# Low weight parts made through PSUM, expert ranks in pairs and an own bank, biases by chunks, 71 tiles, the last sum by eighths

### Which function is being tuned?

```python
x = x + xattn(layernorm(x), ctx)            # 16 heads, softmax(q k / scale) v, output projection and bias
x = x + top2_experts(layernorm(x))          # layer 0: silu((xW1+b1)*(xW2+b2)) W3 + b3, 408 hidden
x = x + xattn(layernorm(x), ctx)
x = x + top2_experts(layernorm(x))          # layer 1: (silu(xW1) * (xW2)) W3, 256 hidden
# combined with softmax gate values of the two chosen experts, normalized to sum 1
```

### What does the change do?

The picking groups of batches 12 to 15 become two pairs, and the steps of all groups are moved: scaling and first choice share a step, and the late pairs do the work before their ranks in one step. Groups whose ranks come at step 32 or later use an own PSUM bank with own semaphores. Scatters are given other steps. The output bias, which was added batch by batch into a buffer XB, is added to X in place, four batches at a time. The low parts of the expert weights, which VectorE subtracted in four pieces, are made as identity x weights minus identity x high parts in PSUM by TensorE and copied back by ScalarE, in sixteen pieces. The expert stages run 71 tiles. The last sum loads, weights and stores in eight parts, and VectorE adds the second result of a part after the first of the next one.

```diff
-PICKS = tuple(range(PICK * k, PICK * k + PICK) for k in range(4)) + (range(16, 18), range(18, 20), range(20, 22), range(22, 24), range(24, 26), range(26, 28), range(28, 30), range(30, 32))
+PICKS = tuple(range(PICK * k, PICK * k + PICK) for k in range(3)) + tuple(range(b, b + 2) for b in range(12, 32, 2))
...
+    TILES = SUBTILES - 1
...
+        negative = ctx.enter_context(nc.sbuf_tensor("negative", [P, P], F32R))
...
-            XB = isb("XB", [P, 2, LONG])
...
-            HIGH_AT, LOW_AT = (B + 1, B + 2, B + 3, B + 4), (B + 5, B + 6)
+            HIGH_AT, LOW_AT = (B + 1, B + 2, B + 3, B + 4), {B + 5: range(0, EXPERTS // 2), B + 6: range(EXPERTS // 2, 2 * EXPERTS)}
+            WEIGHTS = w_low.shape[3]
...
             def stage_steps(batches):
                 e = batches[-1]
-                if e < 20:
-                    return (e + 7, e + 8, e + 9, e + 10)
-                return {21: (28, 29, 29, 30), 23: (30, 31, 31, 32), 25: (32, 32, 33, 34), 27: (34, 34, 35, 36), 29: (36, 36, 37, 38),
-                        31: (38, 38, 38, 39)}[e]
+                late = {23: (30, 30, 31, 32), 25: (32, 32, 32, 33), 27: (34, 34, 34, 35), 29: (36, 36, 36, 37), 31: (37, 37, 37, 38)}
+                return late[e] if e in late else (e + 7, e + 7, e + 8, e + 9)
...
             def uses_x_bank(n):
                 rows = is_batch(n - 6) or reads_xt(n) is not None
-                ranks = len(groups_at(n, 3)) > 0
-                return int(rows) + int(ranks) if n > B else int(rows or ranks)
+                return int(rows or (n < B and len(groups_at(n, 3)) > 0))
 
             def x_count(n):
                 return sum(uses_x_bank(k) for k in range(n + 1))
 
+            LATE = [g for g, batches in enumerate(PICKS) if stage_steps(batches)[3] >= B]
+
             def made_at(n):
-                late = {25: (14, 15), 26: (16, 17), 28: (18, 19), 29: (20,), 30: (21,), 31: (22,), 32: (23,), 33: (24, 25), 35: (26, 27),
-                        37: (28, 29), 39: (30, 31)}
+                late = {23: (12, 13), 24: (14,), 25: (15,), 26: (16, 17), 28: (18, 19), 29: (20, 21), 31: (22, 23), 33: (24, 25), 35: (26, 27),
+                        37: (28, 29), 38: (30, 31)}
                 if n in late:
                     return late[n]
-                return (n - 11,) if n in range(11, 25) else ()
+                return (n - 11,) if n in range(11, 23) else ()
 
             def scattered_at(n):
-                late = {28: (14, 16), 29: (15, 17), 30: (18, 19), 31: (20, 21), 33: (22, 23), 35: (24, 25), 37: (26, 27), 39: (28, 29)}
+                late = {24: (11, 12), 25: (13, 14), 26: (15,), 27: (16, 17), 29: (18, 19), 31: (20, 21), 32: (22, 23), 34: (24, 25),
+                        36: (26, 27), 38: (28, 29), 39: (30, 31)}
                 if n in late:
                     return late[n]
-                return (n - 14,) if n in range(14, 28) else ()
+                return (n - 13,) if n in range(13, 24) else ()
 
             def raised_at(n):
-                late = {32: 25, 34: 27, 36: 29, 38: 31}
-                e = late[n] if n in late else n - 7
-                return [g for g, batches in enumerate(PICKS) if batches[-1] == e and (n in late or e < 24)]
+                e = 31 if n == 37 else n - 7
+                return [g for g, batches in enumerate(PICKS) if batches[-1] == e and (n == 37 or e < 31)]
+
+            def biased_at(n):
+                return 0 if n == 5 else n // CHUNK if n % CHUNK == 2 and CHUNK < n < B else None
...
+            def read_at(c):
+                return 1 if c == 0 else CHUNK * (c - 1) + 2
...
+                def add_bias(k):
+                    if k == 0:
+                        pool.wait_ge(bias_ready, 1)
+                        pool.wait_ge(folded_ready, 2)
+                    pool.wait_ge(xn_ready, 1 + CHUNK * k)
+                    pool.wait_ge(x_done, x_count(read_at(k)))
+                    part = slice(CHUNK * k, CHUNK * k + CHUNK)
+                    nc.gpsimd.tensor_tensor(X[:, part, :], X[:, part, :], bo[:].unsqueeze(1).to_broadcast([P, CHUNK, LONG]),
+                                            ALU.add).then_inc(x_biased, 1)
...
-                    if is_batch(n - 5):
-                        if n == 5:
-                            pool.wait_ge(bias_ready, 1)
-                            pool.wait_ge(folded_ready, 2)
-                        pool.wait_ge(x_done, x_count(n - 2) + 1 if n > 6 else x_count(n - 1))
-                        nc.gpsimd.tensor_tensor(XB[:, n % 2, :], X[:, n - 5, :], bo[:], ALU.add).then_inc(xb_ready, 1)
                     if n in DEVIATED and n < 4:
                         deviation(DEVIATED[n])
                     if c < NCH and r > 0:
                         split_heads(c, slice(0, 2) if r == 1 else slice(r, r + 1))
+                    if biased_at(n) is not None:
+                        add_bias(biased_at(n))
...
-                for b in (30, 31):
-                    scatter(b)
...
+                    bank = bank_c if g in LATE else bank_x
+                    if g in LATE:
+                        pe.wait_ge(v_ready, NCH)
+                        need(pe, ranks_read, LATE.index(g))
+                    nc.tensor.matmul(bank[:, 400:400 + size], not_earlier[:], CH[g % 2][:, 0:size], start=True, stop=False)
+                    nc.tensor.matmul(bank[:, 400:400 + size], ones_16[:], CHI[g % 2][:, 0:size], start=False, stop=True)
                     last = CHI[g % 2][:, 0:size].rearrange("p (e b) -> p e b", e=EXPERTS)[:, :, len(PICKS[g]) - 1]
-                    return nc.tensor.matmul(bank_x[:, 464:464 + EXPERTS], ones_16[:], last, start=True, stop=True)
+                    return nc.tensor.matmul(bank[:, 464:464 + EXPERTS], ones_16[:], last, start=True, stop=True)
...
+                def low_weights(k):
+                    u, e = k // EXPERTS, k % EXPERTS
+                    if k == 0:
+                        pe.wait_ge(max_done, 4 * B)
+                    pe.wait_ge(high_ready, 2 * k // EXPERTS + 1)
+                    need(pe, low_ready, k - 1)
+                    nc.tensor.matmul(bank_s[k % 2][:, 0:WEIGHTS], ident[:], w_low[:, u, e, :].bitcast(F32), start=True, stop=False)
+                    nc.tensor.matmul(bank_s[k % 2][:, 0:WEIGHTS], negative[:], w_high[:, u, e, :], start=False, stop=True).then_inc(low_done, 1)
...
-                        if uses_x_bank(n) == 2:
-                            mm.then_inc(out_done, 1)
-                            pe.wait_ge(x_done, x_count(n - 1) + 1)
-                        for g in groups_at(n, 3):
+                        for g in groups_at(n, 3) if n < B else ():
                             mm = rank(g)
                         mm.then_inc(out_done, 1)
+                    for g in groups_at(n, 3) if n >= B else ():
+                        rank(g).then_inc(ranks_done, 1)
...
+                    for k in LOW_AT.get(n, ()):
+                        low_weights(k)
...
+                def low_part(k):
+                    act.wait_ge(low_done, k + 1)
+                    nc.scalar.activation(w_low[:, k // EXPERTS, k % EXPERTS, :], bank_s[k % 2][:, 0:WEIGHTS], ACT.Copy).then_inc(low_ready, 1)
...
+                    if layer == 0 and n == 2:
+                        nc.scalar.activation(negative[:], ident[:], ACT.Copy, scale=-1.0)
+                    for k in LOW_AT.get(n, ()):
+                        low_part(k)
...
-                def low_weights(i):
-                    dve.wait_ge(high_ready, i + 1)
-                    V.tensor_tensor(split(w_low, i), split(w_low, i).bitcast(F32), split(w_high, i).bitcast(F32),
-                                    ALU.subtract).then_inc(low_ready, 1)
...
+                        elif g - 1 in LATE:
+                            dve.wait_ge(ranks_read, LATE.index(g))
...
                 def residual(k):
-                    dve.wait_ge(xb_ready, k + 1)
-                    return V.tensor_tensor(X[:, k, :], bank_x[:, 2 * P:2 * P + LONG], XB[:, (k + 1) % 2, :], ALU.add)
+                    dve.wait_ge(x_biased, k // CHUNK + 1)
+                    return V.tensor_tensor(X[:, k, :], bank_x[:, 2 * P:2 * P + LONG], X[:, k, :], ALU.add)
...
+                    for pick in () if mid else fourth:
+                        dve.wait_ge(ranks_done, LATE.index(pick.g) + 1)
+                        pick.slots().then_inc(ranks_read, 1)
...
-                    for pick in fourth:
-                        if uses_x_bank(n) == 2:
-                            dve.wait_ge(out_done, x_count(n))
-                            pick.slots().then_inc(x_done, 1)
-                        pick.own_slots()
-                        pick.slot_sums()
-                        pick.slot_numbers()
-                        pick.first_slots()
+                    for pick in fourth if mid else ():
+                        pick.placed()
...
-                    if n in LOW_AT:
-                        low_weights(LOW_AT.index(n))
-
```

(93 more changed lines are left out.)

5 lines of the change are left out of this document (1 added, 4 removed).

### What did one profiled run look like?

How to read it: one execution, slowest core, us unless ns; L and a number is a source line. 1 busy time by engine, 2 the same in 40 slices (tenths; PEclk the granted TensorE clock), 3 DMA queues, 4 the chain that set the end, 5 groups by cost and what they waited for, 6 DMA issues and landing times.

```text
span 850.5 us, 21337 instructions
## 1 busy us (share of the span) xinstructions
PE 703.1 (83%) x5758; PEld 538.6 (63%) x5758; DVE 620.5 (73%) x1975; ACT 494.1 (58%) x1297; POOL 427.6 (50%) x531
## 2 busy tenths in 40 slices
PE   4899999998409999999983898899998707999960
PEld 2556565555309999999981555465554507999960
DVE  5557888897777877777757858888898773555536
ACT  3367777765606666666654346577775714666644
POOL 5623566676752333433342323367767672566650
PEclk8579999996759999999995559999998857999995
DMA  7677677663721222121116555656555322333329
GB/s 205 181 207 214 182 206 197 169 184 94 253 66 46 65 78 58 52 56 54 51 33 180 167 150 147 166 158 192 165 155 140 97 67 61 83 86 90 89 59 289
DMA packets 95055, 110.42 MB, mean 130 GB/s; under 512 B 13367, under 2 KB 70007, under 8 KB 94583
## 3 DMA queue, kind: packets, MB, share of 16 engines
q1 hardware_dynamic: 84414, 85.11, 36.3%
q0 software_dynamic: 9984, 23.41, 8.9%
q10 hardware_dynamic: 544, 0.53, 0.4%
HBM read 61.63 MB, written 47.88 MB: 129 GB/s over the span
## 4 chain that ended last, share of the span: by engine, by line
PE 68%; DVE 13%; issue 7%; POOL 5%; ACT 4%; DMA 3%; ACTq 1%; SPq 0%; DVEq 0%; POOLq 0%
PE bank L1464 16%; PE bank L1479 11%; PE bank L660 7%; PE bank L646 6%; PE bank L667 6%; PE bank L1486 5%; DVE MX_L L1018 4%; POOL sorted_rows L541 4%; PE bank L629 2%; PE bank L616 2%; PE bank L1470 2%; PE bank L688 2%; PE bank L635 2%; ACT E_L L861 2%; PE bank L624 1%
## 5 line engine op out<-in xcount | busy, mean ns | idle before, releaser
L1431 POOL DMA_INDIRECT results<-Y_F,index x144 | 139.3, 968 | 184.3 <-ACT Y_F L1512 143.8
L1018 DVE TENSOR_REDUCE MX_L<-bank 128x4 f32<-128x512 f32 x256 | 164.3, 683 | 59.2 <-PE bank L646 58.2
L861 ACT ACTIVATE E_L<-bank 128x512 f32<-128x512 f32 x256 | 138.6, 594 | 60.3 <-PE bank L660 59.2
L541 POOL DMA_INDIRECT sorted_rows<-XN,IDX_L x128 | 129.5, 1012 | 42.0 <-issue 31.9
L1479 PE MATMUL bank<-dw_L,HT_F 102*128 (+2 forms) x864 | 121.3, 276 | 2.6 <-ACT HT_F L1517 2.6
L1479 PEld LDWEIGHTS bank<-dw_L,HT_F 102*128 102x128 f32 (+2 forms) x864 | 108.3, 192 | 7.0 <-issue 3.6
L1464 PE MATMUL bank<-w_high_L,XH_F 128*128 x288 | 104.9, 364 | 2.9 <-DVE XL_F L1537 2.3
L660 PE MATMUL bank<-QD,KC 97*128 97x512 f32 x256 | 103.5, 489 | 1.8 <-ACT E_L L861 1.3
L646 PE MATMUL bank<-BIG 32*128 32x512 f32 x256 | 72.1, 555 | 30.9 <-DVE MX_L L1018 17.1
L1464 PE MATMUL bank<-w_high_L,XL_F 128*128 x288 | 92.3, 321 | 0.0
L1464 PE MATMUL bank<-w_low_L,XH_F 128*128 x288 | 92.2, 320 | 0.0
(11 more groups left out here) (191 smaller groups left out, 1449.8 us busy)
## 6 DMA issues: line engine op xcount, KB each, us to landing
k_rows_L<-BIG SPq DMA_DIRECT2D x48, 256.0 KB, 4.1
KC<-k_rows_L SPq DMA_DIRECT2D x16, 768.0 KB
q_rows_L<-BIG SPq DMA_DIRECT2D x48, 256.0 KB
QD<-q_rows_L SPq DMA_DIRECT2D x128, 96.0 KB
XG_F<-sorted_rows SPq DMA_DIRECT2D x144, 65.0 KB
R_last<-results SPq DMA_DIRECT2D x4, 1024.0 KB, 9.8
R<-results SPq DMA_DIRECT2D x7, 512.0 KB, 4.9
bias<-in_L_biasB SPq DMA_DIRECT2D x1, 3264.0 KB
```

The lines of the kernel that those rows point to most:

```text
L541: pool.indirect_dma_start(sorted_rows[layer], bass.IndirectOffsetOnAxis(IDX[:, choice, b:b + 1], 0), XN2[:, b, :], None).then_inc(scattere ...
L861: nc.scalar.activation(E[:, g, :, :], by_head(bank_st[g % 2][:]), ACT.Exp, scale=scale).then_inc(exp_done, 1)
L1018: V.tensor_reduce(MX[:, n % 2, QUADS * g:QUADS * g + QUADS], by_head(bank_s[g % 2][:]), AX_X, ALU.max, negate=True).then_inc(max_done, 1)
L1431: pool.indirect_dma_start(results[layer], bass.IndirectOffsetOnAxis(index[:, n:n + 1], 0), Y[:, n % 4, :], None).then_inc(y_out[n % 4], 16)
```

### What were the times without the change?

| | |
|---|---|
| median of 3 runs | 853.45 us (847.71 to 855.01) |
| profiled execution | 852.2 us, span 850.5 us |
| busy, share of the span | PE 83%, VectorE 73%, ScalarE 58%, GpSimd 50% |
| layer 0, 230 to 245 us | TensorE busy 0.44 us of 15; GpSimd 12.14; VectorE 13.05 |
| layer 1, 680 to 700 us | TensorE busy 0.74 us of 20; GpSimd 15.41; VectorE 16.39 |
| 840 to 851 us | VectorE busy 6.82, ScalarE 3.90, DMA share 0.72 |

### What happened to the run time?

Change in run time: +7.3%.

The changed kernel takes 909.81 us (median of four runs, 905.55 to 915.85) and the kernel before, run beside it, 854.23 us (847.71 to 856.26): a ratio of 1.0731, 95% interval 1.0668 to 1.0794. The change made the kernel slower by 7%, outside of the range that was forecast. A ratio is formed from runs within 1.5% of a kernel's fastest; two of the kernels further down scatter more than that, and have a median and a range alone. The profiled execution after spans 905.8 us, against 850.5.

What follows compares the result with a forecast made beforehand. The prediction took GpSimd to bound the end of the hand-over from attention to experts. Gains of 10 (hand-over), 4 (tiles) and 3 us (last sum), less 4 for the extra group, sum to 13 us: 841 us, range 832 to 851.

Steps and rivals of the forecast that it cites:

- the late slots a step or two earlier: Hand-over from attention to experts: late slots come earlier and subtractions leave VectorE, so GpSimd should run without gaps.
- one more group: Attention: an extra picking group adds some sixteen small VectorE operations, costing about 2 us per layer, 4 in all.
- scatters without gaps: Hand-over: GpSimd's twenty transfers and four root operations take 30.2 us against 33.6; 5 us gained per layer, 10 in all.
- The way to slower that the prediction named: Hand-over: sixteen low parts per layer, some 28 us at clock 0.50, delay experts; about 858 us; slower by over 1%: 0.07.
- One tile less per layer: Expert stages: dropping one tile saves 2.54 us in layer 0 and about 1.5 us in layer 1, 4 us.
- The last sum by eighths: Kernel end: eighths start the sum earlier and shorten the last add and store, saving about 3 us.

### Why was the prediction wrong?

**The cause.** The change moves the picking stages of all groups, not of the late ones alone: up to batch 21 the second stage now follows the first in the same step, and most of the rest comes a step earlier. That step of VectorE ends later, TensorE waits up to 2.4 us for the next maxima of the scores, and its granted clock falls to 0.50 for work behind the wait. Steps 10 to 29 of the attention took 141.0 and 141.7 us in the two layers, against 116.4 and 116.8: 49.5 of the 55.3 us. Some 36 of them are longer busy time of TensorE, at a granted clock of 0.86 and 0.83 instead of 1.00 and 0.99, and some 14 are longer idle time. With the stages put back alone the changed kernel took 880.3 us instead of 909.8. With the second stage alone moved in the kernel before, the time rose from 853.0 to 877.6 us, somewhat under half of the loss. The earlier third stage, slots and scatters were not moved by themselves, so their share is open.

**The second part.** The output bias was added in pieces of 0.48 us, and is now added to four batches in 1.34 us, often right behind a head split of 1.05 us, all on GpSimd. Small VectorE operations on tensors in SBUF that meet these last until GpSimd is done. In steps 10 to 29 of the changed kernel seven such operations per layer, all with two inputs, took 1.7 to 2.9 us instead of 0.2; six of the fourteen ended with an addition of the bias and eight with a head split. In the kernel before it was four per layer, of up to 1.3 us. Adding the bias batch by batch again, alone, gave nothing back (916 us against 910), which fits moved stages that keep TensorE waiting anyway; done together with putting the stages back it was worth another 18 us by the medians (862.5 us, runs of 844.8 to 865.9, against 880.3, runs of 875.5 to 885.3). The two costs do not add up. The Trainium skill (GPSIMD Engine Reference, Key points) says that GpSimd shares its SBUF interfaces with VectorE and contends with VectorE instructions that have two SBUF inputs; the trace agrees: with the stages put back alone, a product of two SBUF tensors took 2.73 us and ended with the second of two GpSimd operations, of 1.05 and 1.34 us.

**The step that failed.** The prediction read the moved stages as "the late slots a step or two earlier", a matter of the hand-over, and for the middle of the attention it priced only one more group, sixteen small operations, 2 us per layer. It summed VectorE's added work, and put the moved operations at nothing. In the changed kernel the middle cost 24.6 and 24.9 us per layer. Added work is not what costs: in the kernel before with the second stage alone moved, VectorE's busy time grew by 1 us per layer and the steps by 18.0 and 8.8 us. What counted was the place of the operations, between one step's maxima and the next, where VectorE was the link that TensorE waited for, and the clock behind such a wait. The profile showed this already before the change. In layer 1 TensorE waited 2.01 us for maxima, there behind other work of VectorE, and the clock was low a little later (a row of TensorE's timeline, and the windows view):

```profile
547.94 0.49 PE L646 MATMUL bank<-BIG 32*128 32x512 f32 x2 [2.01 <-DVE MX_L L1018]
```

```profile
549.40:552.80 3.40, 3.40 (x20) 1.17 (x14) 1.97 (x9) 1.11 (x3) 1.12 (x3) 0.50 1.06 259
```

**The hand-over.** A gain of 5 us per layer was forecast from scatters without gaps. The scatters did end earlier behind the last exponential, by 3.1 and 2.6 us, and the transfer that took 2.52 us beside VectorE's subtractions was gone (a second one had taken 1.85 us, which the prediction did not count). But the low parts, now on TensorE and ScalarE, ended at 274.2 us in layer 0, ScalarE issued the padding transfers behind them, and the experts waited for those until 280.6 us while the issue of the last scatter ended at 269.6 us. The stretch became longer by 5.9 and 3.1 us. With the subtractions back on VectorE it was 30.4 and 28.5 us, shorter than the 31.2 and 29.3 of before. The way to slower that the prediction named, low parts that hold the experts back, did occur, but at 6.7 and 4.0 us it is the smaller part of the loss. The sixteen parts of layer 0 took 17.2 us of TensorE and not 28: at full clock a part took about 0.9 us, as estimated, and the clock was at 1.00 from 262 us on, while the estimate had it low for all of them.

**The terms that held.** In these two parts of the sum the mechanism was as forecast. One tile less per layer gave 1.8 and 1.0 us (forecast 2.54 and 1.5). The last sum by eighths gave 2.7 us (forecast 3). The extra pair of batches 12 to 15 was put at 2 us per layer; with stages and bias as before, the steps of one execution were 3.4 and 3.9 us longer than in the kernel before, with the extra pair among what was left.

### What carries over to other kernels?

A schedule table that looks like one for the tail can move work in every step: expand it for a middle step and see which operations then stand between the producer and the engine that waits for it. In a loop where TensorE is nearly full, an operation of another engine is priced by the wait that it causes and by the clock behind that wait, not by its own 0.2 us. Joining small operations of GpSimd into long ones lengthens what it can block on VectorE, and a transfer should not be issued from an engine behind work that it doesn't need.

### What did the runs show of the hardware that was not expected?

A wait of 2.21 us of TensorE, in a stretch where it was otherwise busy, was followed within 2 us by the granted clock's low level (0.50, or 1.2 GHz), and the same value products took 2.08 us instead of 1.16. With the wait filled by products whose result is not used, the clock stayed at 1.00 there and the two steps behind took 10.56 instead of 13.56 us; the kernel went from 909.8 to 892.0 us with more work to do, though the profiled execution does not show most of that in these steps. The Trainium skill (TensorE: Matmul & The Clock Gate, What's actually happening) says that a gate sets the clock by how busy TensorE has been recently; the trace agrees: in steps 10 to 29 of the changed kernel the level fell twelve times, each time at the end of a wait of TensorE for maxima or at most 2.6 us behind it. Not every such wait is followed by a fall: one of 2.01 us in layer 0, which ended at 88.5 us, left the clock at 1.00.

A small VectorE operation was held over two GpSimd operations in a row (2.73 us for a product of 64 columns). In the kernel before casts with a single input were held too, for 1.3 us, and ended with a head split. Maxima that read PSUM were not held: one took 683 ns in the mean, before and after.

How long the clock is low differs from run to run: the kernel with only the low parts put back took 886.4 to 923.1 us in four runs, at a mean granted clock of 0.844 in the shortest and 0.797 in the longest, while the kernel before, in seven runs beside it, stayed within 14 us. That gaps always make a kernel less steady is not shown: the changed kernel stayed within 10 us in four runs.
